# GpSimd multiplies four states by their rows of C in one instruction, in a selective scan on eight cores

## The edit

GpSimd takes the states four at a time, in slots 3, 7, 11 and 15, where it took them two at a time in every odd slot: one instruction over four neighbouring rows of the ring and of `c_rows` (128 x 2048) in place of two over 128 x 1024. Its inflow products move: state 8 from slot 5 to slot 4, state 3 of the next tile from slot 15 to 13, state 5 of the next tile from slot 1 to slot 15 of the tile before; those of 11 and 15 stay in slots 7 and 11. TensorE's sums, before one group of five in slot 9 and then one state in each slot, 5 slots behind its own, come in groups of four, in slots 7, 11, 15 and 3 of the next tile. In the first tile of a chunk GpSimd waits for both pairs of rows of C.

```diff
--- before.py
+++ after.py
@@ -36,7 +36,8 @@
 N_V, N_T, N_S, N_G, N_P = len(BY_VECTOR), len(BY_TENSOR), len(BY_SCALAR), len(BY_DIAG), len(BY_POOL)
 N_B = len(BROADCAST)
 
-POOL_INFLOW = {15: 3, 1: 5, 5: 8, 7: 11, 11: 15}
+POOL_INFLOW = {4: 8, 7: 11, 11: 15, 13: 3, 15: 5}
+QUAD = 4
 SCALE_LEAD, SCALED_RING = 3, 2
 
 
@@ -87,8 +88,7 @@
 Z_MM, Z_TANH, Z_SILU = (5, 6, 6, 8), 10, 13
 Y_COPY, Y_BACK, Y_SKIP, Y_GATE = 6, Y_AFTER - 1, 9, 9
 
-SUM_LAG, SUM_FIRST = 5, 5
-SUMS = {SUM_FIRST - 1 + SUM_LAG: tuple(range(SUM_FIRST))} | {n + SUM_LAG: (n,) for n in range(SUM_FIRST, STATE)}
+SUMS = {n + QUAD - 1: tuple(range(n - QUAD, n)) for n in range(QUAD, STATE + 1, QUAD)}
 
 
 def wait(engine, sem, value):
@@ -835,14 +835,16 @@
                                 settle(pool, pool_fence)
                                 pool.tensor_tensor(xs[:, o % 2, jp, :], xs[:, o % 2, jp, :], zs[:, :],
                                                    ALU.mult).then_inc(gated, 1)
-                            if scan and n % 2 == 1:
-
+                            if scan and n % QUAD == QUAD - 1:
+
+                                first = n + 1 - QUAD
                                 if j == 0:
+                                    pool.wait_ge(c_loaded[first // 2], 16 * (c + 1))
                                     pool.wait_ge(c_loaded[n // 2], 16 * (c + 1))
                                 pool.wait_ge(h_ready, step + 1)
-                                two = slice((step - 1) % H_RING, (step - 1) % H_RING + 2)
-                                pool.tensor_tensor(hs[:, two, 0:T], hs[:, two, 1:], c_rows[:, n - 1:n + 1, :],
-                                                   ALU.mult).then_inc(hc_ready, 2)
+                                at = (step + 1 - QUAD) % H_RING
+                                pool.tensor_tensor(hs[:, at:at + QUAD, 0:T], hs[:, at:at + QUAD, 1:],
+                                                   c_rows[:, first:n + 1, :], ALU.mult).then_inc(hc_ready, QUAD)
 
                 def tensor_chunk(pe, c, scan, front, project):
                     f = c + 1
```

## The program it belongs to

```python
B, L, DIM, D_INNER, D_STATE, D_CONV, DT_RANK = 2, 4096, 512, 1024, 16, 4, 32

xz = layernorm(xf) @ in_proj_w.T            # xf: tokens x channels
xin, z = split(xz, 2)
xs = silu(causal_conv(xin, conv_w) + conv_b)
dt, Bm, Cm = split(xs @ x_proj_w.T)         # 32, 16 and 16 columns
delta = softplus(dt @ dt_proj_w.T + dt_proj_b)
A = -exp(A_log)
def step(h, inp):                           # over the 4096 tokens
    u_t, d_t, b_t, c_t = inp
    dA = exp(d_t[..., None] * A)
    dBu = (d_t * u_t)[..., None] * b_t[:, None, :]
    h = dA * h + dBu
    y = einsum('bdn,bn->bd', h, c_t)
    return (h, y)
y = y + xs * D_skip
out = (y * silu(z)) @ out_proj_w.T
# then the linear attention: q, k, v; softmax of k over tokens; context; output
```

## The kernel as it stood

| | before |
|---|---|
| median of 3 runs | 2267.2 us (2252.61 to 2267.53) |
| profiled execution | 2255.18 us, span of its slowest core 2253.4 us |
| spans of the 8 cores | 2232.1 to 2253.4 us |
| PE, DVE, ACT, POOL busy, share of the span | 87%, 83%, 68%, 80% |
| DMA | 136.34 MB, 61 GB/s |
| 40 slices, DVE busy in tenths | 4549998999899999999999999999999998642435 |
| 40 slices, POOL busy in tenths | 1038989888988898889888988898889999723674 |

### Its profile

One profiled execution on the slowest core, in us unless ns is written; L12 is line 12 of the kernel. 1 busy time (PEld: TensorE's weight loads), 2 busy tenths in 40 slices (PEclk: granted clock), 3 DMA queues, 4 the chain that ended last, 5 costly groups with the idle time before them and its releaser, 6 DMA issues. The chain is left out here.

```text
span 2253.4 us, 32276 instructions; the slowest of 8 cores (2232.1 to 2253.4 us)
## 1 busy us (share of the span) xinstructions
PE 1954.1 (87%) x10662; PEld 1387.5 (62%) x10662; DVE 1864.9 (83%) x1995; ACT 1543.0 (68%) x2873; POOL 1806.8 (80%) x1066
## 2 busy tenths in 40 slices
PE   1748898999899988999899989998999897969997
PEld 0336666666666666666666656665666665648785
DVE  4549998999899999999999999999999998642435
ACT  1448777777777787778877877787787777333453
POOL 1038989888988898889888988898889999723674
PEclk9869999999999999999999999999999999979999
DMA  9160006100610051004200420043003320060000
GB/s 262 40 160 1 1 2 169 43 24 1 170 38 29 1 160 48 29 1 139 69 29 1 113 95 29 1 90 119 29 1 71 119 66 1 1 229 0 1 1 38
DMA packets 92838, 136.34 MB, mean 61 GB/s; under 512 B 26656, under 2 KB 51360, under 8 KB 91648
## 3 DMA queue, kind: packets, MB, share of 16 engines
q1 hardware_dynamic: 88976, 126.95, 19.2%
q10 hardware_dynamic: 3696, 7.34, 1.2%
HBM read 121.86 MB, written 12.40 MB: 60 GB/s over the span
## 5 line engine op out<-in xcount | busy, mean ns | idle before, releaser
L844 POOL TENSOR_TENSOR hs<-hs,c_rows 128x1024 f32<-128x1024 f32 x512 | 1119.1, 2188 | 126.6 <-DVE hs L795 110.7
L795 DVE TENSOR_TENSOR_SCAN hs<-bank,carry,hs 128x512 f32<-128x512 f32 x576 | 711.1, 1263 | 25.4 <-POOL hs L828 20.6
L795 DVE TENSOR_TENSOR_SCAN hs<-da,carry,bank 128x512 f32<-128x512 f32 x448 | 564.3, 1270 | 68.6 <-PE bank L888 28.7
L1032 PEld LDWEIGHTS bank<-identity,hs 128*128 128x128 f32 x4096 | 481.1, 141 | 223.1 <-issue 202.9
L1032 PE MATMUL bank<-identity,hs 128*128 128x128 f32 x4096 | 549.1, 273 | 10.0 <-POOL hs L844 10.0
L557 ACT ACTIVATE bank<-delta,neg_a 128x512 f32<-128x512 f32 x576 | 391.7, 684 | 234.9 <-DVE hs L795 168.1
L828 POOL TENSOR_TENSOR hs<-du,b_rows 128x512 f32<-128x512 f32 x320 | 409.4, 1280 | 45.6 <-DMA b_rows<-b_and_c_rows 25.7
L888 PE MATMUL bank<-b_diag,du_t 128*128 128x128 f32 x2560 | 354.2, 282 | 85.6 <-DVE hs L795 63.4
L888 PEld LDWEIGHTS bank<-b_diag,du_t 128*128 128x128 f32 x2560 | 316.1, 194 | 110.7 <-issue 55.3
L557 ACT ACTIVATE da<-delta,neg_a 128x512 f32<-128x512 f32 x448 | 319.7, 714 | 81.9 <-DVE hs L795 80.9
L922 PE MATMUL bank<-xn,w_in 128*128 128x512 f32 x512 | 263.2, 606 | 36.0 <-DVE xs L730 25.0
(11 more groups left out here) (182 smaller groups left out, 2394.6 us busy)
## 6 DMA issues: line engine op xcount, KB each, us to landing
c_rows<-b_and_c_rows SPq DMA_DIRECT2D x64, 512.0 KB, 10.7
b_rows<-b_and_c_rows SPq DMA_DIRECT2D x72, 256.0 KB, 10.5
w_out<-in_out_proj SPq DMA_DIRECT2D x30, 512.0 KB, 3.7
b_diag<-b_diagonals SPq DMA_DIRECT2D x40, 256.0 KB, 8.2
c_rows<-in_x SPq DMA_DIRECT2D x4, 2048.0 KB, 10.7
x<-x SPq DMA_DIRECT2D x8, 1024.0 KB, 16.8
xn<-in_x ACTq DMA_DIRECT2D x7, 1024.0 KB, 16.2
xres<-in_x SPq DMA_DIRECT2D x28, 256.0 KB, 5.6
```

What stands on the lines that cost most here:

```text
L795: dve.tensor_tensor_scan(state(step), decay, inflow, carry[:, STATE * j + n:STATE * j + n + 1], ALU.mult, ALU.add).then_inc(h_ready, 1)
L844: pool.tensor_tensor(hs[:, two, 0:T], hs[:, two, 1:], c_rows[:, n - 1:n + 1, :], ALU.mult).then_inc(hc_ready, 2)
L1032: mm = pe.matmul(y_ps[:, q * P:(q + 1) * P], weighted(STATE * (JT * c + js) + ns)[:, q * P:(q + 1) * P], identity[:, :], start=ns == 0 and ...
```

## Forecast, written ahead of the run

The prediction took VectorE, with the most work, as the bound, so only its idle time could be won. From 2267 us it took off 24 us of VectorE's waits, giving 2243 us, range 2210 to 2280.

## Timing with the edit

The edit cost 7.7% of the run time.

| | before | after |
|---|---|---|
| median | 2262.43 us (2252.61 to 2267.53, 4 runs) | 2430.86 us (2427.02 to 2450.74, 4 runs) |
| profiled execution, span | 2255.18, 2253.4 us | 2432.84, 2431.0 us |
| spans of the 8 cores | 2232.1 to 2253.4 us | 2407.2 to 2431.0 us |
| PE, DVE, ACT, POOL busy | 87%, 83%, 68%, 80% | 84%, 77%, 64%, 73% |

The kernel became slower: the ratio is 1.0774, 95% interval 1.0713 to 1.0834. The forecast was 2243 us with a range of 2210 to 2280.

A forecast was written before the change was run, and what follows sets the result against it.

The forecast's parts named there:

- way to the slow side: TensorE's in-order sums and state 8's row slip half a microsecond each tile: about 2305 us; slower by over 1%: chance 0.21.
- VectorE has the most work, so only its idle time can be won: In the scan, VectorE is busy 208.76 of 220 us; GpSimd's saving counts only where VectorE waits for it.
- A product of four takes 4.0 us and saves 0.37 us, 95 us in all: On GpSimd, one product over 2048 elements replaces two totalling 4.38 us, 256 times, 1.5 us for each tile.
- Some 24 of 36 us come back on VectorE: VectorE's waits for GpSimd's inflow, 15.7 us, and the turned-back y, 20.5 us, shrink by some 24 us together.
- the row for state 8: On GpSimd, state 8's ring row comes after the product of four, with 1.7 us of slack.

## Looking back

### Why the prediction was wrong

The main cause of the loss of 168 us (2262 to 2431) is where work was placed in the queues of two engines that run in order. The product of four costs time only by what it was placed behind: some 70 us in the slots of the change, nothing that is seen in better ones. The loss has two parts of about the same size, each shown by a run that changes it alone; both include what the lower clock that came with them cost. The forecast failed where its sum gave the new slots no term, and where its way to the slow side put the slip at half a microsecond a tile.

**Part one, GpSimd's queue, about 85 us.** The change put the next tile's inflow of state 5 ahead of the product of states 12 to 15. The inflow needs the ring row of state 9, which TensorE sums in slot 15, behind scan 14. GpSimd waits 212.6 us ahead of it in all (5.4 before), the product starts 4.25 us after its last scan, and TensorE stands 66.2 us at sums for products. With these two instructions exchanged and nothing else, the changed kernel fell from 2427 to 2451 us to 2339 to 2349 us, and the wait to 14.6 us. With products of two, the new inflow slots and the sums in fours together took 2355 to 2373 us against 2345 to 2357 us for the sums in fours alone: the wrong order costs little where a product of two states (2.2 us) stands behind it and not one of four (4.2 us). There the last product starts 4.7 us after scan 15 as well, but it is done 2 us sooner, and TensorE stands 15.1 us at sums and not 66.2.

**Part two, TensorE's queue, about 94 us.** The kernel before sums five states in slot 9 and then one in each slot. In fours the sums come as lumps, 16 transposes in one go; those of slots 3 and 7 stand ahead of the inflow products of states 6 and 10, and they leave slots 9 and 10 without sums. With this one edit the kernel before, its products of two kept, took 2345 to 2357 us, a ratio of 1.0419 (1.0365 to 1.0474). Moving just the lumps of slots 3 and 7 one slot on, behind those inflow products, took VectorE's idle time ahead of scans 6 and 10 from 80 to 2.8 us and the kernel to 2304 to 2311 us.

Step by step:

- **VectorE has the most work, so only its idle time can be won.** Half of the thought: idle time can also be made, and the sum had only waits that shrink. VectorE was busy 208.76 of 220 us, TensorE 201.68 and GpSimd 198.33. VectorE's idle time ahead of scans went from 72.6 to 251.2 us on the slowest core, 178.6 us more, which is about the whole loss.
- **A product of four takes 4.0 us and saves 0.37 us, 95 us in all.** Mis-sized: it takes 4177 ns against 2 x 2188, which saves 0.2 us; GpSimd's products fell by 49.9 us (1119.1 to 1069.2). A straight line through 512 and 1024 elements was too hopeful: from 1024 to 2048 each 512 elements cost 995 ns, not 908. For a two-input add of 2048 elements a partition the Trainium skill, "GPSIMD Engine Reference", section "Elementwise — side-by-side cycle accounting", gives 4497 ns; this trace has 4177 for a product, and the measurement decides.
- **Some 24 of 36 us come back on VectorE.** It did not happen: VectorE's wait for the y that TensorE turns back fell from 20.5 to 10.0 us, but its wait for GpSimd's inflow rose from 15.7 to 27.0 us, so the 36.2 us became 37.0.
- **The way to the slow side: TensorE stands at its sums with 1.2 us of slack, 2305 us.** That TensorE would stand at the last sums was right (66.2 us ahead of its transposes, 10.0 before), and mispriced: the forecast assumed half a microsecond of slip in each tile and gave a loss of over 1% a chance of 0.21. The slip comes from the order of the program: GpSimd waits 3.3 us a tile (212.6 / 64) for the sums of slot 15 before it can make state 5's inflow, and only then takes the product. The forecast looked at the product and at the row for state 8 (9.9 us of wait in all ahead of that inflow), and not at state 5's inflow, which the change had put ahead of the product.
- **Not in the prediction at all: what the sums in fours do to TensorE's other work.** TensorE was busy 201.68 of 220 us, and the inflow products have little room. The forecast gave this nothing. In the kernel before, the last matmul of state 10's inflow starts 1.11 us ahead of its scan, on average; with sums in fours alone 0.50 us, and at the tenth percentile 0.37 us, just in time. A lump of 1.9 us doesn't fit into that.

**Is it TensorE's clock?** In part, and its share stays open. On the slowest core TensorE was at 1.2 GHz and not 2.4 for 226 us of the scan in the changed kernel, 47 us before; 38 of the 256 groups of sixteen transposes took over 2.5 us there where most take 1.91. The lower clock itself comes with the new order: TensorE stood idle 146.9 us ahead of the inflow of state 13, where it has nothing to sum and waits for scan 11 (30.0 before), and 26 of the 39 stretches at half clock begin in that wait or within some 2 us behind it. Two cores of one die also had some 150 us at a granted clock of 0.81; on the slowest the chunk with it took 270.9 us and the six others measured 251.8 to 252.9, some 18 us. What shows that the order costs time without the clock are tiles that ran at full clock from end to end: the third of a chunk took 30.0 us before and 33.7 in the changed kernel, the sixth 29.3 and 30.8, the eighth 24.1 and 26.6. With the sums in fours alone they took 32.2, 30.8 and 25.4 us, and with two of the lumps one slot later 31.2, 29.3 and 24.5; the changed kernel with state 5's inflow put back behind the product took 32.2, 30.8 and 25.4. In the changed kernel the first, second, fifth and seventh tile, where the half clock falls, lost 14 of the 23 us of a chunk; how much of that is the clock no run separates. Where the same tile came both ways the cost was small: the changed kernel's seventh tile took 28.6 us the 13 times it ran at full clock and 28.6 the 35 times it had about 3.4 us at half clock.

**Four states at a time as such.** With the same sums (in fours, those of slots 3 and 7 one slot later) and state 5's inflow behind the last product, products of four took 2311 to 2318 us and products of two 2304 to 2311: ratios 1.0269 (1.0249 to 1.0289) and 1.0239 (1.0215 to 1.0263). Neither a cost nor a gain is shown there. In the slots of the change the product of four does cost: with the same slots and products of two the kernel took 2355 to 2373 us, with products of four 2427 to 2451.

**What stays open.** With the sums of slots 3 and 7 one slot later and state 5's inflow behind the last product, 2.4 to 2.7% are still missing, with products of two and of four. In those two kernels VectorE's idle time that is not ahead of a scan is 86 and 93 us against 46 before; with products of two it waits 41.3 us for the turned-back y (20.5 before) and 18.0 us for the next chunk's mean (4.0 before). The likely reason is that all four last sums now come in slot 4, and that the groups of slots 11 and 15 stayed; this is argued and was not tried. Whether products of four would gain with the sums spread as in the kernel before could not be seen: one state a slot, begun late enough for a product of four, puts state 7's sum behind the inflow of state 3 that needs its row, and took 2317 to 2319 us.

### What to carry to other kernels

Merging operations saves a fixed cost on one engine and moves a deadline on all that follow it: before pricing the saving, write down for each in-order queue what stands ahead of what, which slot frees the buffer that it needs, and how much room each consumer has. Bringing work forward in a queue is safe only if its own wait ends before the work that it overtakes could start; the longer that work is, the more the wrong order costs. And where an engine is 90% busy, put lumps behind, not ahead of, what the bottleneck engine is about to need.

### What the hardware showed beyond the question

GpSimd's product of 128 x 2048 float32 took 4177 ns where 512 and 1024 elements a row took 1280 and 2188 ns, so the cost for each 512 more grew from 908 to 995 ns.
